# Layer norms of the state-space layers: mean subtracted tile by tile, factors in a PSUM bank, evictions all on ScalarE

**Profile.** One profiled execution on the slowest core, in us unless ns is written; L12 is line 12 of the kernel. 1 busy time (PEld: TensorE's weight loads), 2 busy tenths in 40 slices (PEclk: granted clock), 3 DMA queues, 4 the chain that ended last, 5 costly groups with the idle time before them and its releaser, 6 DMA issues.

```text
span 728.6 us, 11701 instructions
## 1 busy us (share of the span) xinstructions
PE 561.1 (77%) x4401; PEld 465.0 (64%) x4401; DVE 482.4 (66%) x1460; ACT 264.9 (36%) x728; POOL 234.2 (32%) x191
## 2 busy tenths in 40 slices
PE   2488977898976796986766859687663878989986
PEld 2365546898976684875665738476563557757766
DVE  2146654463639678269787796968689987617676
ACT  3334320222221413464444635445442642523340
POOL 5000003000000704355455453437254540631145
PEclk9979898998999596896968879696967778999997
DMA  8863105000000000000020011000000000000017
GB/s 140 184 160 106 28 1 100 6 1 3 1 3 1 0 2 0 1 3 0 1 53 0 2 22 31 0 3 15 1 0 2 0 1 1 0 1 1 1 25 153
DMA packets 35624, 19.20 MB, mean 26 GB/s; under 512 B 33736, under 2 KB 34056, under 8 KB 35560
## 3 DMA queue, kind: packets, MB, share of 16 engines
q1 hardware_dynamic: 35272, 18.07, 11.1%
q0 software_dynamic: 288, 0.27, 0.7%
HBM read 11.45 MB, written 3.21 MB: 20 GB/s over the span
## 4 chain that ended last, share of the span: by engine, by line
PE 52%; DVE 35%; issue 4%; ACT 4%; SPq 2%; POOL 1%; DMA 1%; DVEq 0%; ACTq 0%
PE PS L623 10%; DVE BIG L1304 8%; PE PS L615 7%; DVE BIG L1307 6%; PE PS L597 6%; PE PS L823 5%; PE PS L695 5%; PE PS L668 5%; DVE POS L1272 4%; PE PS L813 3%; PE PS L520 3%; PE PS L532 3%; PE PS L509 2%; DVE UC L1191 2%; ACT XTB L943 2%
## 5 line engine op out<-in xcount | busy, mean ns | idle before, releaser
L668 PE MATMUL PS<-IDENT,BIG 112*128 112x112 f32 x392 | 79.1, 355 | 77.5 <-DVE BIG L1307 72.3
L668 PEld LDWEIGHTS PS<-IDENT,BIG 112*128 112x128 f32 x392 | 58.2, 193 | 94.9 <-DVE BIG L1307 85.9
L1272 DVE BATCH_NORM_STATS2 POS<-BIG 112x6 f32<-112x64 f32 x672 | 90.9, 211 | 41.2 <-POOL BIG L1119 40.3
L943 ACT ACTIVATE XTB<-PS,ZT 112x64 f32<-112x64 f32 x448 | 97.4, 333 | 50.2 <-PE PS L623 50.0
L1067 POOL TENSOR_TENSOR BIG<-BIG,MEAN 112x512 f32<-112x512 f32 x24 | 34.9, 1454 | 229.8 <-DVE LNS L1317 229.8
L1119 POOL TENSOR_TENSOR BIG<-BIG,XTB 112x512 f32<-112x512 f32 x56 | 74.0, 1322 | 93.5 <-ACT XTB L943 93.4
L899 ACT COPY UC<-PS 128x448 f32<-128x448 f32 x63 | 42.3, 688 | 86.7 <-PE PS L668 86.6
L623 PE MATMUL PS<-SWD,UC 128*112 128x128 f32 x448 | 69.2, 303 | 0.2 <-ACT XTB L943 0.2
L1307 DVE TENSOR_TENSOR BIG<-BIG,RSTD 112x512 f32<-112x512 f32 x60 | 68.6, 1158 | 0.0
L1304 DVE TENSOR_TENSOR BIG<-BIG,MEAN 112x512 f32<-112x512 f32 x60 | 68.4, 1157 | 0.0
L623 PEld LDWEIGHTS PS<-SWD,UC 128*112 128x112 f32 x448 | 59.9, 199 | 5.1 <-ACT XTB L943 0.4
(11 more groups left out here) (180 smaller groups left out, 829.9 us busy)
## 6 DMA issues: line engine op xcount, KB each, us to landing
XS<-in_x SPq DMA_DIRECT2D x16, 588.0 KB
XS<-R SPq DMA_DIRECT2D x8, 448.0 KB, 8.1
out<-BIG SPq DMA_DIRECT2D x14, 196.0 KB, 3.1
POS<-in_pos SPq DMA_DIRECT2D x1, 392.0 KB, 5.6
R<-in_L_ffn_w SPq DMA_DIRECT2D x4, 64.0 KB, 2.3
out<-BIG SPq DMA_DIRECT2D x2, 112.0 KB, 2.9
out<-BIG SPq DMA_DIRECT2D x2, 84.0 KB, 2.1
CM<-in_L_attn_Bm SPq DMA_DIRECT2D x4, 32.0 KB, 4.4
```

What stands on the lines that cost most here:

```text
L668: last = nc.tensor.transpose(PS[:, b + n % 2, TT * g:TT * g + TT], T[:, k, 8 * h + 2 * g:8 * h + 2 * g + 2, :], IDENT[0:TT, 0:TT])
L943: ins = nc.scalar.activation(GEL[:, n % 2, CH * b:CH * b + CH], PS[0:TT, n % 2, CH * b:CH * b + CH], ACT.Gelu, bias=ZT[:, s % 2, k, b:b + 1])
L1272: ins = v_.bn_stats(ST[:, h, 8 * k + b, :], src[:, k, 8 * h + b, :])
```

**Starting point.**

| what | value |
|---|---|
| median of 3 (lowest to highest) | 723.57 us (722.17 to 723.82) |
| profiled execution: its time, its span | 730.45 us, 728.6 us |
| mean granted TensorE clock | 0.856 of full speed |
| TensorE matmul busy | 561.1 us (77%) |
| VectorE busy | 482.4 us (66%) |
| ScalarE busy | 264.9 us (36%) |
| GpSimd busy | 234.2 us (32%) |
| chain that ended last | TensorE 52%, VectorE 35%, issue 4%, ScalarE 4% |

**Task.**

```python
def _ln(x):
    m = jnp.mean(x, -1, keepdims=True)
    v = jnp.mean((x - m) ** 2, -1, keepdims=True)
    return (x - m) / jnp.sqrt(v + EPS)

def _ssm_layer(h, A, B, C, D):
    ...                       # scan over tokens: state = A state + u B^T ; y = state Cbar + u D^T
    y = jax.nn.gelu(y, approximate=False) + h
    return _ln(y)

h = x @ Win.T + bin_
for l in range(L):            # L = 4
    h = _ssm_layer(h, A[l], Bm[l], Cm[l], Dm[l])
h = _ln(h)
return h @ Wout.T + bout
```

**Patch.** The sum of each token's two half means is taken right behind the tile's statistics, and the mean is subtracted one tile later, in one instruction that halves the sum; in the state-space steps the sums and the factors stand in PSUM bank 6. VectorE multiplies all seven tiles by the factor, and GpSimd has no part of the norms left. The inverse square root takes one Newton step and one longer step in place of three Newton steps, and the second norm's factor is derived from the first. ScalarE evicts all transposed tiles of the state-space steps, after gelus 1 and 2. Only direct product 0 is issued inside the scan chain, at level 3; before it was 0 and 1, at levels 1 and 2. TURN and FEED move transposes and taps.

```diff
-TURN = [0, 2, 4, 6, 7, 7, 7, 7]
-FEED = [0, 0, 0, 0, 4, 12, 20, LC]
+TURN = [0, 0, 2, 3, 7, 7, 7, 7]
+FEED = [0, 0, 0, 0, 0, 9, 15, LC]
 PROJECT = [0, 0, 0, 0, 2, 4, 6, 7]
-ACT_UC = 2
-DVE_N = 5
+EVICT = [0, 0, 2, 7, 7, 7, 7, 7]
...
# TensorE
-                    if s > 0 and r <= 2:
-                        direct(s, r - 1)
+                    if s > 0 and r == 3:
+                        direct(s, 0)
...
-                    if k >= 2 or s == 0:
+                    if k > 0 or s == 0:
                         direct(s, k)
...
# ScalarE
                     gelu(s, k)
-                    if k == 0 and s > 0:
-                        to_uc((s - 1) // 2 + 2, (s - 1) % 2, 0, ACT_UC)
+                    if s > 0:
+                        to_uc((s - 1) // 2 + 2, (s - 1) % 2, EVICT[k], EVICT[k + 1])
...
# VectorE
+            def by_token(q, h, i):
+                if 1 <= q < NL or (q, h) == (NL, 0):
+                    return PS[0:TT, 6, 64 * i:64 * i + 56]
+                return NRM[:, h, i, :]
+
+            def take_mean(q, h, src, k):
+                dve.wait_ge(summed, sums[0])
+                total = by_token(q, h, 0)[:, 8 * k:8 * k + 8].unsqueeze(2).broadcast_to([TT, 8, CH])
+                v_.scalar_tensor_tensor(out=T[:, k, 8 * h:8 * h + 8, :], in0=total, scalar=-0.5, in1=src[:, k, 8 * h:8 * h + 8, :],
+                                        op0=ALU.mult, op1=ALU.add).then_inc(off_mean, 1)
+
+            def statistics(q, h, src, k):
...
                 for b in range(8):
                     ins = v_.bn_stats(ST[:, h, 8 * k + b, :], src[:, k, 8 * h + b, :])
-                if k + 1 == NT:
-                    link(ins)
+                ins.then_inc(stats_set, 1)
+                stats[0] += 1
+                if k > 0:
+                    take_mean(q, h, src, k - 1)
+                dve.wait_ge(stats_set, stats[0])
+                u = slice(8 * k, 8 * k + 8)
+                v_.tensor_tensor(by_token(q, h, 0)[:, u], ST[:, h, u, 1], ST[:, h, u, 4], ALU.add).then_inc(summed, 1)
+                sums[0] += 1
...
             def norm(q, h, src, ready=None, twice=False):
...
-                deviations(h, slice(0, 8 * NT), twice)
-                v_.tensor_copy(LNS[:, 3, 0:1], LNS[:, 4, 0:1]).then_inc(mean_set, 1)
-                normalise(h, src, 0, DVE_N)
+                take_mean(q, h, src, NT - 1)
+                deviations(q, h, twice)
+                place = ORDER.get((q, h), (q, h))
+                dve.wait_ge(off_mean, (2 * place[0] + place[1] + 1) * NT)
+                rstd = by_token(q, h, 1).rearrange("p (k b) -> p k b", b=8).unsqueeze(3).broadcast_to([TT, NT, 8, CH])
+                for k in range(NT):
+                    t = T[:, k, 8 * h:8 * h + 8, :]
+                    v_.tensor_tensor(t, t, rstd[:, k], ALU.mult).then_inc(t_ready, 1)
...
-            def to_uc(r, h):
-                for k in range(ACT_UC, NT):
...
-                if s + 1 < STEPS:
-                    to_uc(s // 2 + 2, s % 2)
```

More of the change, by code:

```diff
@@ L143, in tower @@
         FLAG = sb("FLAG", [1, 1], I32)
-        LNS = sb("LNS", [TT, 6, 56])
-        MEAN = sb("MEAN", [TT, 2, 56])
-        RSTD = sb("RSTD", [TT, 2, 56])
+        LNS = sb("LNS", [TT, 5, 56])
+        NRM = sb("NRM", [TT, 2, 2, 56])
         SC = sb("SC", [CH, 2, 2, HP, LC + 1])
@@ L220, in tower @@
         zt_ev = sem("zt_ev")
-        mean_set = sem("mean_set")
-        t_ready_p = sem("t_ready_p")
+        stats_set = sem("stats_set")
+        summed = sem("summed")
+        off_mean = sem("off_mean")
         res_b = sem("res_b")
@@ L396, in normed @@
             q, h = ORDER.get((q, h), (q, h))
[L397 to L400, removed]
+            eng.wait_ge(t_ready, (2 * q + h) * NT + k + 1)
         POOL_E = list(range(7, HALVES, 4))
@@ L665, in transposes @@
                     if n >= 2:
-                        pe.wait_ge(uc_ready, n if k == ACT_UC and r > 1 else n - 1)
+                        pe.wait_ge(uc_ready, n - 1)
                     for g in range(HP):
@@ L1058, in _ @@
             toeplitz(1)
[L1061 to L1068, removed]
             for h in range(2):
-                norm(0, h, RES)
-                pool.wait_ge(t_ready, (h + 1) * DVE_N)
+                pool.wait_ge(off_mean, (h + 1) * NT)
                 rv = RES[:, :, 8 * h:8 * h + 8, :]
@@ L1096, in last_norm @@
             def last_norm(h):
-                norm(5, h, RES)
-                for k in (DVE_N - 1, NT - 1):
-                    normed(pool, 5, h, k)
+                normed(pool, 5, h, NT - 1)
                 for k in range(NT):
@@ L1122, in _ @@
                     last_norm(0)
-                norm(1 + l, h, T)
                 if s in (1, 3):
@@ L1145, in link, with rsqrt @@
                 dve.wait_ge(dve_ch, chain[0])
-            def rsqrt(v, y, t, link=link):
+            def rsqrt(v, y, t, link=link, out=None):
                 link(v_.tensor_scalar(t.bitcast(I32), v.bitcast(I32), 1, None, ALU.logical_shift_right))
                 link(v_.tensor_scalar(y.bitcast(I32), t.bitcast(I32), -1.0, float(0x5f3759df), ALU.mult, ALU.add))
[L1151 to L1154, removed]
+                link(v_.scalar_tensor_tensor(out=t, in0=y, scalar=-0.1875, in1=y, op0=ALU.mult, op1=ALU.mult))
+                link(v_.tensor_tensor(t, t, v, ALU.mult))
+                link(v_.scalar_tensor_tensor(out=y, in0=t, scalar=0.5625, in1=y, op0=ALU.add, op1=ALU.mult))
+                link(v_.scalar_tensor_tensor(out=t, in0=y, scalar=64.0 / 9.0, in1=y, op0=ALU.mult, op1=ALU.mult))
+                link(v_.tensor_tensor(t, t, v, ALU.mult))
+                link(v_.scalar_tensor_tensor(out=t, in0=t, scalar=-10.0 / 3.0, in1=t, op0=ALU.add, op1=ALU.mult))
+                link(v_.scalar_tensor_tensor(out=y if out is None else out, in0=t, scalar=5.0, in1=y, op0=ALU.add, op1=ALU.mult))
             def degree_diagonal(link):
@@ L1266, in _ @@
                     scale(l, g)
-            def statistics(q, h, src, k, twice=False):
+            stats, sums = [0], [0]
+            def by_token(q, h, i):
[8 more added lines that the diff above has]
+            def statistics(q, h, src, k):
                 if k == 0 and q > 0:
@@ L1272, in statistics @@
                     ins = v_.bn_stats(ST[:, h, 8 * k + b, :], src[:, k, 8 * h + b, :])
-                if k + 1 == NT:
-                    link(ins)
-            def deviations(h, u, twice):
-                me, mo, mean, rstd = ST[:, h, u, 1], ST[:, h, u, 4], MEAN[:, h, u], RSTD[:, h, u]
-                diff, var, tmp, total, square, eps_var = (LNS[:, i, u] for i in range(6))
+                ins.then_inc(stats_set, 1)
+                stats[0] += 1
+                if k > 0:
+                    take_mean(q, h, src, k - 1)
@@ L1281, in deviations @@
+                dve.wait_ge(stats_set, stats[0])
+                u = slice(8 * k, 8 * k + 8)
+                v_.tensor_tensor(by_token(q, h, 0)[:, u], ST[:, h, u, 1], ST[:, h, u, 4], ALU.add).then_inc(summed, 1)
+                sums[0] += 1
+            def deviations(q, h, twice):
+                me, mo, rstd = ST[:, h, :, 1], ST[:, h, :, 4], by_token(q, h, 1)
+                diff, tmp, total, square, eps_var = (LNS[:, i, :] for i in range(5))
                 v_.tensor_tensor(diff, me, mo, ALU.subtract)
-                v_.tensor_tensor(total, me, mo, ALU.add)
@@ L1283, in deviations @@
-                link(v_.tensor_tensor(tmp, ST[:, h, u, 2], ST[:, h, u, 5], ALU.add))
-                v_.tensor_scalar(mean, total, 0.5, None, ALU.mult)
+                link(v_.tensor_tensor(tmp, ST[:, h, :, 2], ST[:, h, :, 5], ALU.add))
                 v_.tensor_tensor(square, diff, diff, ALU.mult)
-                link(v_.tensor_scalar(tmp, tmp, 1.0 / CH, None, ALU.mult))
-                link(v_.scalar_tensor_tensor(out=var, in0=square, scalar=0.25, in1=tmp, op0=ALU.mult, op1=ALU.add))
-                link(v_.tensor_scalar(eps_var, var, EPS, None, ALU.add))
@@ L1289, in deviations @@
[L1289 to L1293, removed]
-                    rsqrt(eps_var, total, tmp)
[L1295 to L1307, removed]
+                link(v_.tensor_scalar(tmp, tmp, 1.0 / CH, EPS, ALU.mult, ALU.add))
@@ new lines, in deviations @@
+                link(v_.scalar_tensor_tensor(out=eps_var, in0=square, scalar=0.25, in1=tmp, op0=ALU.mult, op1=ALU.add))
+                if not twice:
+                    rsqrt(eps_var, total, tmp, link, rstd)
+                else:
+                    rsqrt(eps_var, total, tmp)
+                    link(v_.tensor_tensor(tmp, total, total, ALU.mult))
+                    link(v_.tensor_scalar(eps_var, tmp, -EPS, 1.0 + EPS, ALU.mult, ALU.add))
+                    rsqrt(eps_var, diff, tmp)
+                    link(v_.tensor_tensor(rstd, total, diff, ALU.mult))
@@ L1314, in norm @@
                         ready(k)
-                        statistics(q, h, src, k, twice)
-                deviations(h, slice(0, 8 * NT), twice)
```

(5 more changed lines are left out.)

**Predicted.** The prediction took a chain through VectorE, with no engine full, to bound the steady steps. Saving 3.6 us a step over seven steps gives 25 us, with the other norms even: 699 us, range 687 to 712.

**Outcome.** The edit saved 2.8% of the run time.

The changed kernel took 702.55 us (median; 701.46 to 705.71) against 723.11 us before: a ratio of 0.972, with a 95% interval of 0.969 to 0.976. That is 20.6 us faster, where 24.6 us was forecast (699 against 723.57). A second set of runs of both kernels gave 0.964 (0.959 to 0.970).

A forecast was written before the change was run, and what follows sets the result against it.

The forecast's parts named there:

- a chain through VectorE set the pace: Steady steps: layer norm's subtract and multiply beside GpSimd, then VectorE's five evictions, set the 31.64 us step.
- ScalarE would then set the step: Steady steps after the change: gelus 12.1 us, evictions 3.7, scan chain about 8, waits on TensorE about 4: 28 us.
- the scan chain (8 us): ScalarE's part of a steady step: scan with one direct product less in it, about 8 us, estimated from its gap between gelus.
- waits on TensorE (4 us): ScalarE's waits in a steady step, about 4 us, the longer block of taps before the scan among them.
- Subtract moved under the gelus, one multiply left per tile: Steady steps: subtract uses VectorE's 4.5 us wait in the gelu phase; seven multiplies end about 5 us after the factors.
- Evictions to ScalarE, transposes and direct products moved: Steady steps: all seven evictions go to ScalarE at 0.53 us each, 3.7 us; one direct product less in the scan chain.
- The length of a step: Steady steps: 31.64 us before, 28 us after, saving 3.6 us a step and 25 us over seven steps.
- The norms outside the steps: Norms before and after the state-space layers: even within 2 us, seven subtracts more in the statistics against a shorter tail.

**Why the prediction was right, and where its terms were off.**

The prediction was 699 us with a range of 687 to 712; 702.55 us was measured. The main cause is the one it named: in the steady steps of the state-space layers a chain through VectorE set the pace, TensorE and ScalarE waited for normalised and transposed tiles, and the change took VectorE off that chain. Between the second and the last copy of the state terms lie six whole steps. In them VectorE's subtracts and multiplies were 29.8% of the chain that ended last; in the changed kernel nothing of VectorE is on it. TensorE's idle time there fell from 51.2 to 21.2 us with its busy time nearly the same (144.1 and 142.8 us), ScalarE's waits ahead of gelus and evictions fell from 64.1 to 8.4 us, and the six steps from 195.3 to 164.05 us.

One link of the mechanism was not right. It was said that ScalarE would then set the step. In the changed kernel TensorE does, with 68.9% of the chain in the six steps against ScalarE's 28.0%, and it is busy for 87% of them against 65%. The forecast of 28 us a step came out near the measured 27.34 all the same; its sum had the scan chain (8 us) and waits on TensorE (4 us) in it, in which TensorE works.

- **Subtract moved under the gelus, one multiply left per tile.** It was said that the normalising would shrink from a contended stretch to about 5 us. It took 4.27 us for seven tiles. With the new norms and the old schedule the six steps took 171.9 us, so this half alone brings 23.4 of the 31.3 us. How that divides between the place of the subtract and the two engines no longer blocking each other is not shown. With the old norms all on VectorE, the three steps in which GpSimd didn't hold VectorE up took 27.4 to 30.2 us and the other three 34.6 to 36.6 us, these at a granted TensorE clock of 0.69 to 0.74; the six together took 194.3 us.
- **Evictions to ScalarE, transposes and direct products moved.** It was said that ScalarE could carry them: 3.7 us a step were forecast, 3.6 measured. The schedule alone, on the old norms, brought 12.2 us, which the prediction had not set apart. The two halves add up to 35.6 us (23.4 and 12.2), 4.3 more than both together brought; the schedule alone also ran at a lower granted clock (0.77, against 0.80 before and 0.83 in the changed kernel), so this split is a rough one.
- **The length of a step.** 28 us were forecast against 31.64, read from one step. The six steps average 32.55 us before and 27.34 after, so the gain was 5.2 us a step, not 3.6. The step chosen was a short one: others took up to 34 us. Not all waiting saved was time saved: ScalarE got 12.2 us more work, and its other waits, in the scan chain and ahead of it, grew by 12.3 us (36.8 to 49.1 us, what busy time and the two waits leave of the six steps).
- **The norms outside the steps.** This is the term that was wrong. They were to come out even within 2 us. The head, the stage with the first two norms, became 8.0 us longer, and the stage behind the steps 4.3 us shorter. The reason is one line of the change that the prediction passed over: GpSimd's residual adds, 8.7 us per norm, no longer wait for the normalised tiles but for the means, and so run beside the short operations that compute the factors. In the first norm seven of those then took about 1.2 us in place of 0.2, and the factors came 6.9 us later. With that one wait moved back the head took 108.7 us in place of 120.5, and the kernel 691.93 us, 0.948 of before.
- **Factors in PSUM.** The prediction gave them no term, rightly: with sums and factors in SBUF the steps took the same 165.5 us. The subtract took 906 ns in place of 676, all of it in VectorE's idle time.

So two terms were off in opposite directions. At 3.6 us a step six steps would have gained 21.8 us; they gained 31.3, 9.5 more. In the head 8 us were lost that were not seen. That the sum came out close is in part luck.

The blocking fits the Trainium skill, page "SBUF — State Buffer", section "SBUF: two separate sides": VectorE and GpSimd share one pair of SBUF ports, whose lock an instruction holds to its end, while the other engine waits. The trace agrees: seven short VectorE operations in a row took 1.16 to 1.27 us each, the length of one GpSimd add (8.70 us for seven).

What stays open: how much of the old norms' cost was blocking. With GpSimd out of them the time fell by 2.1%, although the six steps as a sum did not: 6.4 us were won in the head and 8.0 us behind the steps, where those norms stand too, but also 7.1 us in the first stage, whose code is the same. There the granted clock was 0.95 against 0.91. What made the clock differ between executions of the same code, no run here shows.

**What to carry to other kernels.**

When two engines share an operand port, look at what a moved wait puts beside a chain of short operations: a 0.2 us operation can cost as much as the neighbour's long one, and a chain of twelve such operations is a bad place for it. Judge a change by the stages that it acts on, and read the granted clock of a stage before its length is put down to the edit; two kernels with equal totals had won their time in different places. Where a norm stands between two stages, work that needs only the mean can be done while tiles still come in, and only the factor has to wait for the last one.

**What the runs showed of the hardware.**

- Beside GpSimd's adds, one VectorE operation on 56 elements took 1.16 to 1.27 us, also one with a single SBUF input (the tensor_scalar at 236.09: 1.27 us, against 0.18 us without the adds).
- Statistics (one SBUF input) kept their 209 to 212 ns beside GpSimd, and the subtract with one operand in PSUM its 676 ns; with both operands in SBUF it took 906 ns on average.
- It goes the other way too: with the old norms all on VectorE, one GpSimd add that started at 318.06 among VectorE's subtracts and multiplies took 5.28 us, against 1.27 us undisturbed, and VectorE's operations were not held up.
- The stage ahead of the head, the same code in every kernel but for two short operations, took 209.8 to 219.0 us over eight profiles, at a mean granted TensorE clock of 0.95 in the shortest and 0.91 in the longest.
